# Moving value products and gate products across the two edges of a triangular-solve stage

### Which function is being tuned?

```python
def _L0_attn_ref(...):                      # a0
    q, k, v = (hidden_states @ W).reshape(B, T, H, D) for W in (Wq, Wk, Wv)
    beta = hidden_states @ Wb + bb
    q, k = _rope(q, k)
    L = strict_softmax(k k^T * scale) * beta
    u = solve_triangular(L + I, v, lower=True)
    o = softmax(causal(q k^T * scale)) u
    return o @ Wo
def _L0_ffn_ref(...):                       # f0
    gate = silu((x @ fp8(gate_w)) * gate_scale)
    up = (x @ fp8(up_w)) * up_scale
    return (gate * up) @ fp8(down_w) * down_scale
x = x + xattn0(layernorm(x), ctx)           # x0
x = x + attn0(layernorm(x))                 # a0
x = x + ffn0(layernorm(x))                  # f0
x = x + xattn1(layernorm(x), ctx); x = x + attn1(layernorm(x)); x = x + ffn1(layernorm(x))
```

### What was edited?

In the slot ahead of the solve stage (g = 7) the value projection of tile 8 is issued behind the transposes of its queries and keys, and ScalarE copies the values behind the keys. In the last solve slot (g = 15) the layer norm of tile 17 is transposed and split right behind the key scores, and the gate and up products of the first two blocks of `f0` are issued ahead of the first solve step instead of around the last attention. VectorE transposes the probabilities ahead of the last update, and runs the last normalisation, residual, rounding quarter and split without a slot of its own. ScalarE takes the exponentials earlier and issues one silu on a dummy column behind them. The third and fourth block stand where the first to third stood.

```diff
...
         ones = sb("ones", [P, P])
         neg_half = sb("neg_half", [P, 1])
+        silu_table = sb("silu_table", [P, 1])
         scale_bc = sb("scale_bc", [P, H])
...
             return g - A0[0]
+        def before_solve(g):
+            return g + 1 == A0[0]
+        def last_solve(g):
+            return g == A0[-1]
         def attends_late(g):
...
                 a = attn_index(g)
                 quant_quarter(*BESIDE_SOLVE[quarter_at(g, 0)])
+                if last_solve(g):
+                    take_a(g + 2)
                 act.wait_ge(kk_shifted, a0_index(g) + 1)
...
                 next_lk(g, 2)
                 quant_quarter(*BESIDE_SOLVE[quarter_at(g, 2)])
+                if last_solve(g):
+                    exponentials(g)
+                    nc.scalar.activation(silu_table[:], neg_half[:], ACT.Silu)
+                    return
                 take_a(g + 2)
...
                 if is_attn(g) and normalised_here(g) and g < F1_STATS:
                     normalise(g + 3)
-                take_v(g + 1)
+                if not before_solve(g):
+                    take_v(g + 1)
                 take_a(g + 2)
                 take_q(g + 1)
                 take_k(g + 1)
+                if before_solve(g):
+                    take_v(g + 1)
                 if normalised_here(g) and (not is_attn(g) or g >= F1_STATS):
...
                 dve.wait_ge(kk_mm, n + 1)
                 softmax_shift(B_S, 1, cst[:, C_STRICT:C_COS], kk_shifted)
+                if last_solve(g):
+                    take_a(g + 2)
                 if a0_index(g):
...
                 solve_step(g, 3)
                 causal_shift(g)
+                if last_solve(g):
+                    transpose_p(g)
+                    solve_step(g, 4)
+                    sum_p()
+                    o_norm(g)
+                    residual(g - 1)
+                    quarter_beside_solve(g, 2)
+                    split_o(g)
+                    return
                 solve_step(g, 4)
...
             split_ctx(0)
             dve.wait_ge(consts_loaded, 16)
-            for g in RUN1[2:]:
+            for g in RUN1[2:-1]:
                 a0_slot(g) if g in A0 else slot(g)
...
                 k, v, y = k_project(g + 1), v_project(g + 1), out_project(g - 1)
                 score_kk(g)
+                if last_solve(g):
+                    ln_transpose(g + 2)
                 issue(q_project(g + 1))
                 if attends_late(g - 1):
                     attend(g - 1)
+                if last_solve(g):
+                    gate_up(0, 0)
+                    gate_up(0, 1)
                 issue(k, 8)
...
                 issue(y, 1)
                 score_qk(g, 1)
-                if transposed_here(g):
+                if transposed_here(g) and not last_solve(g):
                     ln_transpose(g + 2)
...
                 o_transpose(g - 1)
                 issue(k_project(g + 1))
-                issue(v_project(g + 1))
+                if not before_solve(g):
+                    issue(v_project(g + 1))
                 issue(beta_project(g + 1))
...
                 issue(out_project(g - 1))
                 qk_transpose(g + 1)
+                if before_solve(g):
+                    issue(v_project(g + 1))
                 for f in f1_at(g, F1_SIGN):
...
                 a0_slot(g) if g in A0 else slot(g)
-            gate_up(0, 0)
             attend(2 * TILES - 1)
-            gate_up(0, 1)
+            gate_up(0, 2)
             o_transpose(2 * TILES - 1)
-            gate_up(0, 2)
+            gate_up(0, 3)
             issue(out_project(2 * TILES - 1))
             for c in range(TILES // CHUNK):
-                for m in range(3 if c == 0 else 0, MT):
+                for m in range(4 if c == 0 else 0, MT):
                     gate_up(c, m)
...
```

### Where does the old version spend its time?

The page is one execution under the profiler, slowest core; times in us unless marked ns, Lnnn a source line. Parts: engine busy times, 40 slices in busy tenths (PEclk is TensorE's granted clock), DMA queues, the critical chain, the costliest instruction groups (busy, mean ns, idle before and its releaser), DMA issues.

```text
span 773.0 us, 33975 instructions
## 1 busy us (share of the span) xinstructions
PE 706.8 (91%) x15594; PEld 587.1 (76%) x15594; DVE 552.0 (71%) x1039; ACT 279.3 (36%) x502; POOL 102.9 (13%) x191
## 2 busy tenths in 40 slices
PE   7899988989999999878979999987999999999965
PEld 6787867767777777767969898966887888877854
DVE  5898746877888787775855453546997777877763
ACT  4542242434534524442844241523432211122121
POOL 3210121121021010100001010111010101211121
PEclk9999999999999999989999999997999999999988
DMA  8333000010101010101120030022310000000001
GB/s 295 106 117 116 3 6 3 7 58 5 58 4 59 3 59 4 59 3 58 56 83 1 1 123 1 1 81 92 101 29 3 3 4 3 3 17 16 15 16 55
DMA packets 16654, 33.32 MB, mean 43 GB/s; under 512 B 2048, under 2 KB 2176, under 8 KB 16512
## 3 DMA queue, kind: packets, MB, share of 16 engines
q1 hardware_dynamic: 15856, 29.95, 11.6%
q0 software_dynamic: 512, 1.05, 0.7%
q10 hardware_dynamic: 144, 0.15, 0.1%
HBM read 29.05 MB, written 2.10 MB: 40 GB/s over the span
## 4 chain that ended last, share of the span: by engine, by line
PE 74%; DVE 11%; issue 9%; ACT 2%; POOL 1%; DMA 1%; SPq 0%; DVEq 0%; ACTq 0%; POOLq 0%
PE ps L1226 15%; PE ps L1092 12%; PE ps L1096 11%; PE ps L1425 11%; PE ps L1094 10%; PE ps L1459 6%; PE ps L1126 3%; PE ps L1247 2%; PE ps L1216 2%; PE ps L1288 1%; DVE stats L749 1%; DMA xres<-x 1%; DVE row_max L770 1%; DVE sc L768 1%; PE ps L1257 1%
## 5 line engine op out<-in xcount | busy, mean ns | idle before, releaser
L1092 PE MATMUL ps<-wt,a_hi 128*128 128x512 f32 x252 | 107.2, 425 | 0.3 <-issue 0.2
L1096 PE MATMUL ps<-wt,a_lo 128*128 128x512 f32 x252 | 102.4, 406 | 0.1
L1094 PE MATMUL ps<-wt,a_hi 128*128 128x512 f32 x252 | 101.7, 403 | 0.3 <-issue 0.3
L1226 PEld LDWEIGHTS ps<-solve 32*32 32x32 f32 x5120 | 72.1, 108 | 30.5 <-issue 21.5
L1226 PE MATMUL ps<-solve 32*32 32x64 f32 (+1 forms) x5120 | 79.5, 215 | 16.1 <-issue 6.0
L434 POOL TENSOR_SCALAR norm<-mean_var 128x1 f32<-128x1 f32 x48 | 13.8, 288 | 582.3 <-DVE mean_var L750 581.7
L1425 PE MATMUL ps<-a_hi,wt 128*128 128x256 f32 x320 | 77.0, 284 | 1.8 <-issue 1.8
L1425 PE MATMUL ps<-a_lo,wt 128*128 128x256 f32 x320 | 76.7, 281 | 0.0
L523 ACT ACTIVATE ex<-sc 128x512 f32<-128x512 f32 x32 | 20.2, 632 | 149.7 <-DVE sc L771 149.7
L1425 PEld LDWEIGHTS ps<-a_hi,wt 128*128 128x128 f32 x320 | 61.3, 192 | 2.1 <-issue 1.9
L503 ACT ACTIVATE xn<-xres,norm 128x512 f32<-128x512 f32 x48 | 39.0, 814 | 61.7 <-POOL norm L440 61.7
(11 more groups left out here) (132 smaller groups left out, 1440.2 us busy)
## 6 DMA issues: line engine op xcount, KB each, us to landing
raw<-gate_w SPq DMA_DIRECT2D x3, 1024.0 KB, 5.3
raw<-up_w SPq DMA_DIRECT2D x3, 1024.0 KB, 5.3
raw<-down_w SPq DMA_DIRECT2D x3, 1024.0 KB, 5.4
raw<-a_wqkv SPq DMA_DIRECT2D x3, 1024.0 KB, 5.2
raw<-x_wo SPq DMA_DIRECT2D x2, 1024.0 KB, 6.7
raw<-a_wo SPq DMA_DIRECT2D x2, 1024.0 KB, 5.5
out<-xres SPq DMA_DIRECT2D x8, 256.0 KB, 2.0
xres<-x SPq DMA_DIRECT2D x1, 1280.0 KB, 11.3
```

The costliest lines, as they stand in the source:

```text
L1092: nc.tensor.matmul(dst, hi(k), w_hi_of(k), start=(k == 0), stop=False)
L1094: nc.tensor.matmul(dst, hi(k), w_lo_of(k), start=False, stop=False)
L1096: last = nc.tensor.matmul(dst, lo(k), w_hi_of(k), start=False, stop=(k == nk - 1))
L1226: last = nc.tensor.matmul(dst(h, rows), lhs(h, rows), rhs(h, rows), start=True, stop=True)
```

### How fast was the old version?

| what | value |
|---|---|
| median of 3 runs | 772.94 us |
| profiled execution | 774.88 us, span 773.0 us |
| TensorE matmuls busy | 706.8 us, 91% of the span |
| VectorE, ScalarE busy | 552.0 us, 279.3 us |
| mean granted TensorE clock | 0.971 |
| the chain that ended last | TensorE 74%, VectorE 11%, issue 9%, ScalarE 2% |
| stretch 345 to 357 us | TensorE busy 10.55, VectorE 7.58, ScalarE 4.79 us, clock 1.00 |
| stretch 357 to 371 us | TensorE busy 12.29, VectorE 6.34, ScalarE 2.93 us, clock 0.88 |
| stretch 371 to 382 us | TensorE busy 10.58, VectorE 9.62, ScalarE 10.09 us, clock 1.00 |
| stretch 382 to 394 us | TensorE busy 7.81, VectorE 11.61, ScalarE 11.62 us, clock 0.97 |

### What was predicted before the run?

TensorE was taken to bound the solve stage, VectorE and ScalarE the first pair of f0 behind it. Entry and exit terms summed as 772.9 - 2.8 - 4.4 = 765.7 us, range 761.5 to 769.5.

### What happened to the run time?

The kernel now needs 0.52% less time.

| | before | after |
|---|---|---|
| median of 20 runs each | 771.79 us | 766.16 us |
| ratio of the times, 95% interval | | 0.9948 [0.9928, 0.9968] |
| the same on another chip (16 and 7 runs) | 769.22 us | 764.39 us, ratio 0.9926 [0.9898, 0.9954] |
| profiled execution, its span | 774.88, 773.0 us | 766.29, 764.4 us |
| mean granted TensorE clock | 0.971 | 0.980 |

The kernel became faster by 0.52%, 4.0 us of 771.79, with an interval of 2.5 to 5.6 us. The medians stand 5.6 us apart, but the ratio is worked out from the fast runs alone and is not the quotient of the medians. The spans of the two profiled executions differ by 8.6 us, more than that: part of it lies where both programs have the same code. From the start of the fourth pair's down products in `f0` to the last VectorE instruction one took 268.4 us and the other 261.2.

A forecast was written before the change was run, and what follows sets the result against it.

The forecast's parts named there:

- the exit's term: End of the solve stage: the last output product, which the first split of f0 awaits, ends 4.4 us sooner.
- Entry, forecast 2.8 us: Entry of the solve stage: value products moved behind the transposes run while ScalarE copies the keys; gain 2.8 us.
- Exit, the mechanism: First split of f0 waits for the last output product; VectorE's and ScalarE's pace behind it stays; attention expected at 357.9.
- The 0.5 us that the split of the layer norm: Ahead of the first solve step: the split put into VectorE's chain loses 0.5 us, counted within the 4.4 us.
- The silu table load: ScalarE's silu table load, 1.3 us, has slack either way and pays nothing.
- Exit, the size: Last output product ends near 366.3 instead of 370.7, 4.4 us sooner; gate product about 2.0 us, output product about 2.8.
- two things: Exit: gate product moved into the 4.4 us gap, probabilities transposed before the last update; attention at 357.9 instead of 362.0.
- The way to lose: Late, low-clock gate products delay the last tile's solve steps 4 to 5 us, entry gain lost to issue waits: about 773 us.

The follow-up runs named there:

- the exit's part alone: The whole change with the value projection of tile 8 put back where the kernel before had it; median 768.52 us, 0.9964 [0.9932, 0.9996] of the kernel before.

### Why was the prediction right, and the exit's term too large?

The forecast was 765.7 us with a range of 761.5 to 769.5; the kernel takes 766.16 us (771.79 before, 20 runs each). The main cause of the gain is that two stretches of TensorE's at the edges of the solve stage were shortened: at the entry the value products now run while ScalarE writes the keys, and at the exit the last attention starts sooner. Each was tried alone: the entry gives 3.0 us (interval 0.2 to 5.9), the exit 2.8 us (0.3 to 5.2), 5.8 together. The sum forecast was 7.2 us; measured were 4.0 us (interval 2.5 to 5.6) on one chip and 5.7 us (3.5 to 7.8) on another. That 766.16 us lies so near the forecast is in part luck: the sum started from 772.94 us, a median of 3 runs, 1.15 us above that of 20, and this made up for most of what the median fell short of 7.2 us.

- **Entry, forecast 2.8 us: right.** Value products of 2.8 us were to run while ScalarE writes the keys. The stretch from the transposes of the output of tile 6 to the first key scores went from 16.04 to 13.22 us, to the same 0.02 us in every trace with the move, and TensorE's wait from 3.00 to 0.20 us. The solve slots behind it take 214.5 to 219.0 us with the move and 215.1 to 215.9 without, so nothing is shown to be given back.
- **Exit, the mechanism: right up to the first down product.** The end was to hang on the last output product, with the pace of VectorE and ScalarE behind it unchanged. It is 22.62 us from the end of that product to the first down product, and 22.63 before. Behind that the forecast put nothing, but each later pair of tiles takes 0.2 us longer in all six traces with the exit's part (35.8 us from one pair's down products to the next's, and 35.6 in the two without): about 0.6 us, of a cause that is not shown. The last attention was forecast at 357.9 on the timeline of before, 27.45 us behind the last key scores; it came at 27.18. The 0.5 us that the split of the layer norm, moved ahead of the first solve step, was to cost VectorE's chain showed as 0.42: the second solve step starts 12.16 us behind the last key scores, and 11.74 before. The silu table load, 1.28 us, has slack: ScalarE waits another 3.35 us for the output product.
- **Exit, the size: 4.4 us forecast, 2.8 measured alone. This is the term that the traces show too large.** The time alone can't show it, since its interval of 0.3 to 5.2 us holds 4.4. The term counted the gate products and the output product at 2.0 and 2.8 us, which is full clock. The clock is not the same in each execution of one program: with the whole change, the granted clock behind the last solve step was 1.00 in one profile and 0.54 on average over 6 us in another, and the output product ended 36.4 and 40.1 us behind the last key scores, 1.4 us of it by a later start of the attention. With the exit's part alone the attention started at the same 27.18 us as in the first of these, the clock was 0.54, and the product ended at 39.7: 3.3 us for the clock and a longer wait in mid-attention. Over four profiled executions of the new order up to there (36.4, 38.6, 39.7 and 40.1) the mean is 38.7, over two of the old (40.2 and 42.7) it is 41.5: 2.8 us. So few executions that lie this far apart give no firm mean, and that the exit alone gave 2.8 us in time too may be chance: its profiled execution took 771.97 us, 3.5 us over the median of its runs. The one execution of the whole change that kept full clock gained 3.8 us over the one of before: a wait of 0.60 us in mid-attention was not counted.
- **What of the exit pays.** The forecast named two things, the gate product that moved and the probabilities transposed ahead of the last update. With the two gate products put behind the last attention instead of into the gap ahead of the first solve step, the kernel took 769.5 us (0.9961 [0.9932, 0.9991], and 0.9948 [0.9928, 0.9968] with them in the gap), and the stretch from the last key scores to the first down product was 63.1 us: 0.4 to 0.8 us longer than in the two executions that lost the clock with the products in the gap, but 4.1 us longer than in the one that kept it. The times can't tell the two orders apart. At a like clock, then, that the products fill a gap is worth under 1 us, by one execution and because VectorE and ScalarE set the pace behind it. The rest of the exit's gain goes with the attention, which the whole change started 4.4 and 3.0 us sooner than before. No gate product stands ahead of it (from its start to that of the attention 3.3 us before), the split comes early and the probabilities are already transposed. These three were not tried one by one.
- **The way to lose: did not come.** The two gate products were to start late at the low clock and push the solve steps back by 4 to 5 us. They started 4.1 us behind the key scores after an issue wait of 1.20 us and ran at full clock. The second step starts 12.16 us behind the key scores with them and also with them put behind the attention, so its delay of 0.42 us is not theirs. With them ahead of the first step the clock 8 to 16 us behind the key scores was 1.00 in all five traces, and 0.76 to 0.81 in the three without: there the first step took 3.25 to 3.64 us, and 2.9 to 3.4 with them, 0.7 to 1.1 us of it an issue wait.

Where the clock fell behind the last solve step, TensorE had done the 128 small products of that step, waited 1.2 to 1.8 us, and was in or at the products behind that wait; it was then granted 0.50, which is 1.2 GHz, for some us, and 2.4 GHz again. In the first profile of the whole change it waited 1.65 us in the same place, and the clock stayed at 1.00. The Trainium skill, "TensorE: Matmul & The Clock Gate", section "Part 1: The HAM clock gate", says that the clock follows how busy the engine has been, and that how many matmuls run slow at a kernel's start varies between runs of one kernel. On the second point the traces agree, in mid-kernel too: 0.54 and 1.00 in the same stretch of one program. On the first they don't decide here, since much the same wait, 1.64 and 1.65 us, stood ahead of both.

What makes the clock fall in one execution and stay in another is not settled. Five dummy products ahead of the attention went with a clock of 1.00 in their one trace, but the kernel was not faster with them (0.9947 [0.9919, 0.9975] and 0.9926 without, on one chip).

### What carries over to other kernels?

When a gap is filled, ask what stood ahead of the critical product and no longer does: where other engines set the pace behind, that can be worth more than the filled gap, as it was here at a like clock. Price a term that stands behind a wait of TensorE at both clock levels, and don't take the better one. Compare stretches between fixed points over several executions, since a single pair of spans (8.6 us here) can be twice the real difference.

### What was not expected of the hardware?

- One program lost the clock in one profiled execution and not in another, in the same place: from the start of the last attention to the end of the output product took 9.2 us in one and 11.6 in the other.
- Waits put down to issue, up to 2.9 us in the solve slots of the first profile after, lie in different places from trace to trace, mostly among the small solve products. One solve slot that the change leaves alone took from 32.2 to 35.7 us over the eight traces.
- The later pairs of `f0`, whose code the change leaves alone, take 35.8 us each instead of 35.6 wherever the exit's part is in the program.
- A dummy product of 128x128 fp32 ones is two matmul records, and 32 take 7.31 us at full clock, 0.23 us each.
